# High parts of two feed-forward weights made by five GpSimd DMAs, and a new order of work on every engine

### Which function is being tuned?

```python
x = x + jnp.tanh(g_xattn[0]) * _L0_xattn_ref(_layernorm(x, axis=-1), ctx_1024, Wq, Wk, Wv, Wskip)
x = x + jnp.tanh(g_ffn[0]) * _L0_ffn_ref(_layernorm(x, axis=-1), c1_w, c2_w, w1, w2t)

# _L0_ffn_ref, DIM 512, INTER 1792, SPARSITY 32, RANK 16
inter = xf @ c1_w.T @ c2_w.T
blk = inter.reshape(B * T, INTER // SPARSITY, SPARSITY)
idx = jnp.argmax(blk, axis=-1) + jnp.arange(0, INTER, SPARSITY)
h = jax.nn.relu(jnp.einsum('bkm,bm->bk', w1[idx], xf))
out = jnp.einsum('bk,bkm->bm', h, w2t[idx])
```

### What does the change do?

Chunks 2 to 13 of w1's high part and all 14 of w2's no longer come from ScalarE or GpSimd instructions. Five DMAs that GpSimd issues read the same float32 data from DRAM again and round it on the way. In tile 2 the products A and v are made in three passes over 128 columns, as tile 1's are, so that VectorE has two subtractions fewer to add up. The lists of all engines are reordered; of these the early part is shown.

```diff
-    POOL_BOTH = (2, 3)
+    W1_HI = ((2, 4), (4, 8), (8, 14))
+    W2_HI = ((0, 4), (4, 14))
...
+            def load_w1_hi(n):
+                ks = slice(*W1_HI[n])
+                nc.gpsimd.dma_start(w1T_hi[:, ks, :], w1T[:, ks, :]).then_inc(s_w1_hi[n], 16)
+
+            def load_w2_hi(n):
+                ks = slice(*W2_HI[n])
+                nc.gpsimd.dma_start(w2_hi[:, ks, :], w2[:, ks, :]).then_inc(s_w2_hi[n], 16)
...
             def w2_low(k):
-                pool.wait_ge(w2_hi_ready, k + 1)
+                pool.wait_ge(s_w2[k // 2], 16)
+                pool.wait_ge(s_w2_hi[run_of(W2_HI, k)], 16)
...
             up_low(1)
-            c2_low()
+            load_w1_hi(0)
             normalise(0, 0)
+            load_w1_hi(2)
             normalise(0, 1)
             normalise(1, 0)
-            w1_high(2)
+            x_rstd_step(2)
+            load_w2_hi(0)
+            load_w1_hi(1)
+            normalise(1, 1)
+            c2_low()
+            ctx_low(2)
+            up_low(2)
+            mean1(3)
             w1_low(0)
...
             PT_high(1, 0)
             w1_high(1)
-            tanh_gates()
-            w1_high(4)
+            c2_high()
+            up_high(2)
+            mean(3)
             PT_high(1, 1)
...
+            x_up(2)
             PT_low(0, 1)
-            x_stats_step(2)
-            inv_sums(1, 1)
             PT_low(1, 0)
             x2_step(0)
             PT_low(1, 1)
-            x_up(2)
+            AV_low(2)
             xf_step(0)
             x2_step(1)
-            AV_low(2)
+            xfT_low(0)
             xf_step(1)
-            w1_low(8)
-            xfT_low(0)
-            xfT_low(1)
             row_max(2, 0)
             row_max(2, 1)
+            t_low(0)
+            xfT_low(1)
+            w1_low(8)
...
             def AV_low(t):
                 dve.wait_ge(AV_hi_ready, t + 1)
                 A_rest(t)
-                if t == 1:
+                if t <= 2:
                     v_rest(t).then_inc(AV_lo_ready, 1)
                     return
...
+            AV(2)
             xattn(1)
-            AV(2)
-            turn_xf(0)
             keep_busy(4)
             keep_busy(4)
-            keep_busy(4)
-            turn_xf(1)
+            turn_xf(0)
             energy(2)
             low_rank(0)
+            turn_xf(1)
+            keep_busy(4)
+            inter(0, 0)
             low_rank(1)
             HT(0, 0)
-            inter(0, 0)
-            HT(0, 1)
             inter(1, 0)
             turn_probs(2, 0)
-            HT(0, 2)
+            HT(0, 1)
```

More of the change, by code:

```diff
@@ L238, in flamingo_gated_layer @@
         s_w2 = [sem(f"w2_{n}_in") for n in range(STEPS)]
+        s_w1_hi = [sem(f"w1_hi_{n}_in") for n in range(len(W1_HI))]
+        s_w2_hi = [sem(f"w2_hi_{n}_in") for n in range(len(W2_HI))]
         s_first = [sem(f"first{n}_turned") for n in range(FIRSTS)]
@@ L340, in pool_chunks, with run_of @@
             return sum(1 for j in range(k + 1) if j in POOL_CHUNKS)
-        def act_chunks(k):
-            return sum(1 for j in range(k + 1) if j not in POOL_BOTH)
+        def run_of(runs, k):
+            return next(n for n, (first_k, end) in enumerate(runs) if first_k <= k < end)
         def three_passes(ps, lhs_hi, lhs_lo, rhs_hi, rhs_lo, start=True, stop=True):
@@ L527, in _ @@
             up_low(1)
-            c2_low()
+            load_w1_hi(0)
             normalise(0, 0)
+            load_w1_hi(2)
             normalise(0, 1)
             normalise(1, 0)
-            w1_high(2)
+            x_rstd_step(2)
[6 more added lines that the diff above has]
+            mean1(3)
             w1_low(0)
-            normalise(1, 1)
+            rstd2_step(0)
+            zero_t()
             c1_low()
[L536 to L539, removed]
+            w1_low(1)
             rstd2_step(1)
-            w1_low(1)
-            zero_t()
-            w1_high(3)
+            rstd1_step(3)
             w1_low(2)
+            normalise(2, 0)
             w1_low(3)
+            normalise(2, 1)
             w1_low(4)
-            mean1(3)
-            normalise(2, 0)
             w1_low(5)
+            ctx_low(3)
+            w1_low(6)
             w2_low(0)
-            w1_low(6)
-            normalise(2, 1)
+            w2_low(1)
             w1_low(7)
-            rstd1_step(3)
-            w2_low(1)
+            load_w2_hi(1)
+            up_low(3)
+            hT_low(0, 0)
+            hT_low(0, 1)
+            mean1(4)
+            rstd2_step(2)
             w2_low(2)
@@ L558, in _ @@
             w2_low(4)
[L559 to L562, removed]
             w2_low(5)
-            up_low(3)
+            ctx_low(4)
+            hT_low(0, 2)
+            normalise(3, 0)
+            normalise(3, 1)
             w2_low(6)
+            hT_low(0, 3)
             w2_low(7)
             w2_low(8)
[L568 to L571, removed]
+            rstd1_step(4)
             w2_low(9)
-            normalise(3, 1)
+            rstd2_step(3)
+            hT_low(0, 4)
+            up_low(4)
             w2_low(10)
             w2_low(11)
-            hT_low(0, 4)
+            w2_low(12)
             hT_low(0, 5)
[L578 to L582, removed]
+            w2_low(13)
             hT_low(0, 6)
-            w2_low(13)
             for p in range(1, NP):
@@ L606, in _ @@
                     normalise(b, 1)
+                if a + 2 < TILES:
+                    ctx_low(a + 2)
                 hT_low(p, 2)
@@ L615, in _ @@
                 hT_low(p, 6)
+                if a + 2 < TILES:
+                    up_low(a + 2)
         @block.scalar
@@ L759, in c1_high @@
                                      ).then_inc(c1_hi_ready, 1)
+            G_high()
             ctx_high(0)
-            G_high()
+            ctx_high(1)
+            WT_high()
             tanh_table()
-            WT_high()
-            ctx_high(1)
+            tanh_gates()
             up_high(0)
+            c1_high()
             A0_high()
             w1_high(0)
-            c1_high()
             v0_high()
@@ L794, in _ @@
-            w2_high(0)
             xfT_high(0)
+            centre(3)
+            t_high(0)
             xfT_high(1)
-            t_high(0)
             exps(2, 0)
             t_high(1)
-            w1_high(10)
             exps(2, 1)
+            ctx_high(3)
             PT_high(2, 0)
[L803 to L808, removed]
             PT_high(2, 1)
+            norm1(3)
+            up_high(3)
@@ L810, in _ @@
             relu(0, 0)
-            norm1(3)
             relu(0, 1)
-            w2_high(5)
-            w2_high(6)
+            relu(0, 2)
+            hT_high(0, 0)
+            hT_high(0, 1)
+            relu(0, 3)
             mean(4)
[L816 to L824, removed]
-            xfT_high(2)
-            w2_high(8)
@@ L827, in _ @@
-            w2_high(9)
+            ctx_high(4)
+            AV_high(3)
+            xfT_high(2)
+            centre(4)
+            hT_high(0, 2)
+            exps(3, 0)
+            exps(3, 1)
+            hT_high(0, 3)
+            PT_high(3, 0)
             relu(0, 4)
-            AV_high(3)
             relu(0, 5)
-            hT_high(0, 2)
-            hT_high(0, 3)
-            exps(3, 0)
             t_high(2)
[L835 to L838, removed]
@@ L839, in _ @@
             PT_high(3, 1)
[L840 to L842 removed]
             hT_high(0, 4)
[L844 removed]
+            norm1(4)
             hT_high(0, 5)
[L846 to L847 removed]
             up_high(4)
             xfT_high(3)
[L850 removed]
             AV_high(4)
             t_high(3)
+            relu(0, 6)
+            relu(1, 0)
+            hT_high(0, 6)
             exps(4, 0)
             exps(4, 1)
[L855 removed]
@@ L883, in _ @@
                 hT_high(p, 2)
+                relu(p, 3)
                 if p < NP - 1:
@@ L886, in _ @@
                     exps(b, 1)
[L887 to L891, removed]
+                if a + 2 < TILES:
+                    ctx_high(a + 2)
                 if p < NP - 1:
@@ L894, in _ @@
                     PT_high(b, 1)
+                    t_high(a)
+                hT_high(p, 3)
+                relu(p, 4)
+                relu(p, 5)
                 hT_high(p, 4)
                 if a + 2 < TILES:
+                    AV_high(a + 2)
                     norm1(a + 2)
-                    up_high(a + 2)
-                    AV_high(a + 2)
                 if p < NP - 1:
@@ L902, in _ @@
                 relu(p, 6)
-                hT_high(p, 5)
+                if a + 2 < TILES:
+                    up_high(a + 2)
                 if p < NP - 1:
                     t_high(b)
+                hT_high(p, 5)
                 hT_high(p, 6)
+                if a + 2 < TILES:
+                    exps(a + 2, 0)
                 if p < NP - 1:
@@ L1095, in _ @@
             inv_sums(0, 1)
+            row_max(1, 1)
             inv_sums(1, 0)
-            row_max(1, 1)
+            x_stats_step(2)
             PT_low(0, 0)
```

(120 more changed lines are left out.)

87 lines of the change are left out of this document (28 added, 59 removed).

### What does the profiler show before the change?

One profiled execution on the slowest core, in us unless ns is written; L12 is line 12 of the kernel. 1 busy time (PEld: TensorE's weight loads), 2 busy tenths in 40 slices (PEclk: granted clock), 3 DMA queues, 4 the chain that ended last, 5 costly groups with the idle time before them and its releaser, 6 DMA issues.

```text
span 231.6 us, 4016 instructions
## 1 busy us (share of the span) xinstructions
PE 224.0 (97%) x1450; PEld 197.7 (85%) x1452; DVE 167.5 (72%) x302; ACT 114.0 (49%) x327; POOL 112.8 (49%) x131
## 2 busy tenths in 40 slices
PE   7799799999999999999999999999999999999995
PEld 2566599998878989899988899899988899999994
DVE  2969979999979867798578596798667666592612
ACT  3898775966764637377533237455521312132220
POOL 4687979999787716233740406222720402240240
PEclk9999999999999999999999999999999999999999
DMA  6989994211100103210201013110200022201102
GB/s 190 400 281 263 410 399 80 45 23 25 22 12 11 27 0 113 27 23 0 48 0 23 0 25 113 24 23 4 45 3 11 13 45 93 45 14 34 23 0 91
DMA packets 21331, 17.54 MB, mean 76 GB/s; under 512 B 16320, under 2 KB 17344, under 8 KB 21312
## 3 DMA queue, kind: packets, MB, share of 16 engines
q1 hardware_dynamic: 20880, 17.03, 24.7%
q10 hardware_dynamic: 432, 0.26, 0.5%
HBM read 11.29 MB, written 2.33 MB: 59 GB/s over the span
## 4 chain that ended last, share of the span: by engine, by line
PE 90%; DVE 4%; DMA 2%; ACT 1%; POOL 1%; issue 1%; DVEq 0%
PE ffn L347 12%; PE ffn L348 12%; PE ffn L349 12%; PE HT L347 11%; PE HT L349 11%; PE HT L348 11%; PE in L1333 3%; PE att L1280 3%; PE att L347 3%; PE att L349 3%; PE att L348 3%; PE in L1317 2%; DMA rows<-in_x 2%; PE att L1297 2%; PE att L1293 1%; PE att L1292 1%
## 5 line engine op out<-in xcount | busy, mean ns | idle before, releaser
L510 POOL TENSOR_TENSOR hT_lo<-h,hT_hi 128x512 fp32r<-128x512 f32 x28 | 36.4, 1303 | 60.6 <-ACT hT_hi L716 60.5
L347 PE MATMUL HT<-xfT,w1T_hi 128*128 128x256 f32 x208 | 58.9, 283 | 0.0
L348 PE MATMUL HT<-xfT,w1T_hi 128*128 128x256 f32 x208 | 58.7, 282 | 0.0
L349 PE MATMUL HT<-xfT,w1T_lo 128*128 128x256 f32 x208 | 58.6, 282 | 0.0
L347 PE MATMUL ffn<-w_hi,hT_hi 128*128 128x512 f32 (+1 forms) x112 | 43.0, 384 | 0.0
L348 PE MATMUL ffn<-w_lo,hT_hi 128*128 128x512 f32 (+1 forms) x112 | 42.6, 380 | 0.0
L349 PE MATMUL ffn<-w_hi,hT_lo 128*128 128x512 f32 (+1 forms) x112 | 42.6, 380 | 0.0
L348 PEld LDWEIGHTS HT<-xfT,w1T_hi 128*128 128x128 f32 x208 | 39.1, 188 | 0.4
L347 PEld LDWEIGHTS HT<-xfT,w1T_hi 128*128 128x128 f32 x208 | 39.1, 188 | 0.4
L349 PEld LDWEIGHTS HT<-xfT,w1T_lo 128*128 128x128 f32 x208 | 39.3, 189 | 0.0
L1032 DVE TENSOR_TENSOR_SCAN first<-doubling,in 128x512 bf16<-128x512 bf16 (+1 forms) x32 | 34.7, 1085 | 0.8
(11 more groups left out here) (192 smaller groups left out, 423.5 us busy)
## 6 DMA issues: line engine op xcount, KB each, us to landing
w_raw<-in_w1T SPq DMA_DIRECT2D x7, 512.0 KB, 6.1
w_raw<-in_w SPq DMA_DIRECT2D x7, 512.0 KB, 9.6
out<-rows SPq DMA_DIRECT2D x7, 256.0 KB, 2.0
rows<-in_x SPq DMA_DIRECT2D x1, 1024.0 KB, 13.9
c_rep<-c_rows SPq DMA_DIRECT2D x8, 112.0 KB, 3.5
rows<-in_x SPq DMA_DIRECT2D x2, 256.0 KB, 4.0
rows<-in_x SPq DMA_DIRECT2D x1, 512.0 KB, 8.4
firstT<-first SPq DMA_TRANSPOSE x32, 2.4
```

Of the source, the lines that this page charges most:

```text
L347: nc.tensor.matmul(ps, lhs_hi, rhs_hi, start=start, stop=False)
L348: nc.tensor.matmul(ps, lhs_hi, rhs_lo, start=False, stop=False)
L349: return nc.tensor.matmul(ps, lhs_lo, rhs_hi, start=False, stop=stop)
L510: nc.gpsimd.tensor_tensor(hT_lo[:, m % 2, :], h[:, m % 2, :], hT_hi[:, m % 2, :].bitcast(f32), ALU.subtract).then_inc(hT_lo_ready, 1)
```

### How fast was the old version?

| | |
|---|---|
| median of 3 runs | 234.57 us |
| the profiled execution | 233.46 us |
| its span | 231.6 us |
| TensorE (PE) busy | 224.0 us, 97% |
| VectorE (DVE) busy | 167.5 us, 72% |
| ScalarE (ACT) busy | 114.0 us, 49% |
| GpSimd (POOL) busy | 112.8 us, 49% |
| rounding of w2 on ScalarE | 14 instructions, 8.1 us |
| rounding of w1 on ScalarE | 12 instructions, 7.1 us |
| first product of the feed-forward part | 30.33 us |

### What was predicted before the run?

TensorE was taken to bound the kernel from its first feed-forward product at 30.33 us. Minus 1 us in attention, plus 1.5 us for copies, plus 0.3 us: 234.57 + 0.8 = about 235.4 us, range 231.8 to 240.5.

### What happened to the run time?

Run time went up by 5.1%.

The changed kernel takes 246.24 us (median of 4; 245.53 to 246.90) where the kernel before, on the same chip, takes 234.68 us: ratio 1.0506, 95% interval 1.0480 to 1.0533. It is 11.6 us slower. The profiled spans are 245.1 and 231.6 us, 13.5 us apart.

What follows compares the result with a forecast made beforehand.

Steps and rivals of the forecast that it cites:

- The side (slightly slower): Whole kernel: 235.4 us against 234.57 us; chances faster by over 1% 0.27, within 1% 0.38, slower by over 1% 0.35.
- That TensorE bounds the kernel from its first feed-forward product on, and that roundings taken from ScalarE and GpSimd bring nothing there: From 30.33 us on: TensorE hardly waits, its product count stays, and freeing ScalarE and GpSimd frees engines that are not the limit.
- Minus 1 us in the attention part: Ahead of 30.33 us: VectorE loses two subtractions of about 0.3 us and GpSimd work between normalisations, winning perhaps 1 us.
- c2's copies at about 29.7 us, with 1 to 2 us for traffic: Before the inter step: split ready at about 20.4 us, copies there at about 29.7 us undisturbed, plus 1 to 2 us lateness.
- That the 6.8 MB of extra reads fit before they are needed, with 0.3 us for it: After the copies: engines have room, 39 GB/s from 40 us, so reads mostly fit; small wait possible at w1's chunks 4 to 7.
- The strongest way to the other side, copies by 28 us and 232.2 us: Ahead of feed-forward: copies land by 28 us, attention gains its 1.15 us wait and half the filling, giving 232.2 us.

### Why was the prediction wrong?

The forecast was 235.4 us, in a range of 231.8 to 240.5 us; measured were 246.24 us against 234.68 us. The side (slightly slower) was right, the size was not: 0.8 us were forecast and 11.6 us came.

**The main cause.** There is not one but two. The new orders without GpSimd's weight DMAs, with the roundings left on ScalarE, take 241.89 us, ratio 1.0313: 7.1 us. The DMAs on top of them bring it to 246.24 us: 4.4 us more. The DMAs put alone into the old orders cost more than that, 248.65 us (ratio 1.0611, 14.6 us more than the kernel before on that chip) where the last of them is kept away from the transposing DMAs and 260.6 to 275.8 us where it is not. So the two prices do not add up, and the split into 7.1 and 4.4 us holds for this order of taking them. In the changed kernel's trace the two meet in one place, a 7.1 us wait of TensorE for c2's copies: the orders make c2's way through DRAM start late, and the DMAs in flight slow its first step, the write of c2's rows, behind which the first copy is issued after 7.4 us instead of 2.2 us.

**That TensorE bounds the kernel from its first feed-forward product on, and that roundings taken from ScalarE and GpSimd bring nothing there: held.** Nothing was gained behind that point: the part from the first feed-forward product to the last took 198.35 us before, all of it busy, and 201.1 us after.

**Minus 1 us in the attention part: wrong sign.** Tile 1's transposition came at 31.07 us instead of 27.45 us, 3.6 us later. The forecast summed VectorE's and GpSimd's steps and did not ask what TensorE's clock would do. With two unread products moved from ahead of A0 and c1's rounding moved ahead of A0's, TensorE idled 1.24 us instead of 0.30 us before the first energy step and was at a granted clock of 0.50 from 10 to 14 us, its level of 1.2 GHz. With those two moves undone the clock was full for 30 us, the first feed-forward product came 2.6 us earlier and the kernel took 244.37 us, 1.9 us less. But even then tile 1's transposition came at 27.75 us, 0.3 us later than before the change: at the full clock the gain was still not there, although the change takes more from VectorE than the forecast's two subtractions of 0.3 us. What it takes from tile 2 is three additions, 0.88 us in the trace of the kernel before. The Trainium skill, "TensorE: Matmul & The Clock Gate", What's actually happening, says that the throttled clock is the default and that activity releases it. The trace agrees in part: the clock was 0.50 behind the 1.24 us idle and again from 38 to 42 us, in and behind the 7.1 us wait, and was 1.00 again from 16 us and from 44 us on; but the execution also begins at 1.00, with TensorE busy for 0.34 us of the first 2. One execution with the same two moves and c2 split early, in which TensorE idled 0.6 us there, kept the full clock, and with the new orders and no weight DMA it fell behind idles of 0.71 and 0.97 us, so how near to the edge the old list stood is open.

**c2's copies at about 29.7 us, with 1 to 2 us for traffic: this is the step that failed.** They were needed at 32.5 us and there at 39.6 us. Two terms were mis-sized. c2's split was put at 20.4 us and the write was issued at 23.51 us, since tile 1's last normalisation ended at 22.80 us and not at 19.8 us. That is the half clock: with the two early moves undone it ended at 19.47 us and the write was issued at 20.18 us, though GpSimd's DMA issues of 0.74 and 0.54 us stood right in front of it there too. And the way through DRAM was put at 9.3 us plus 1 to 2 us; it took 16.1 us, and 10.4 us in the same orders without the weight DMAs, so the traffic cost 5.7 us, of which 5.2 us lie in the write of c2's rows. The forecast saw that the engines were full (368 GB/s) and priced that as little. When c2 was split early again, with the two moves undone, the copies started at 18 us and still landed at 36.8 us, the last after 15.3 us. When the DMAs were held on top of that until the copies were there, each copy took 3.2 us (median). The Trainium skill, "DMA: Bandwidth & Descriptors", Issuing engines are not separate DMA queues, says that DMAs of all issuing engines run on the same 16 DMA engines and interleave; the traces agree: with c2 split early and the weight DMAs in flight, a copy took 10.8 us (median) instead of 3.5 us before the change, and the window from 20 to 30 us moved 267 instead of 368 GB/s.

**That the 6.8 MB of extra reads fit before they are needed, with 0.3 us for it: wrong.** Moving the DMAs moved the wait. Held behind the copies they let w1's chunks 8 to 13 land at 37 us; VectorE stood 3.7 us in front of them and the kernel took 242.65 us. In the old orders, with the fifth DMA issued right behind the fourth, VectorE waited 7.9 us for raw chunks of w1 and GpSimd 5.7 us for rounded ones. The forecast read the 39 GB/s from 40 us on as room, but there was none: in the changed kernel the window from 40 to 50 us moved 407 GB/s. The extra bytes are only one part of that. The forecast did not see that SyncE's raw loads of w1's last chunks and of w2 stand behind c2's split in its list and move with it: in the new orders without any weight DMA of GpSimd, the engines moved nothing from 14 to 20 us and 265 GB/s from 40 to 50 us, where it was 39 GB/s.

**The strongest way to the other side, copies by 28 us and 232.2 us: not seen.** With the weight DMAs held behind the copies these did land by 28 us, and the time was 242.2 us, and 242.7 us with two small GpSimd steps moved ahead; its other condition, a gain in the attention part, was seen in no run.

**What stays open.** Of the 7.1 us of the new orders without the weight DMAs, 3.5 us lie ahead of the first feed-forward product (33.81 against 30.33 us; 1.2 us of them the wait for the copies, with the half clock in the rest) and 3.7 us behind it. Waits add up to 2.5 us of the latter; the other 1.2 us have no wait in the profile, and which of the reordered steps carries them was not tried. Nor was it tried how much of the 7.1 us comes from where that kernel puts ScalarE's 26 roundings, or from SyncE's raw loads, which wait behind c2's split. That the collision with the transposing DMAs makes the step from 249 us to 260 to 276 us was shown by moving one DMA; why the queues slow each other so much was not. With c2 split early three of four executions took 258 to 266 us; none of the three was profiled.

### What carries over to other kernels?

A rounding moved from an engine to a DMA is not free: it reads the data a second time, and where the DMA engines are full in the stretch that matters, it delays every other transfer in it, a small one that is waited for most of all. Count the bytes due by the first heavy product, not the average over the span, and look at which small transfers with a waiter are in flight. Before moving a step that an engine's list waits for, look at what that list issues behind it: here the late split of c2 also held back ten raw loads. Taking work from engines that are not the limit won nothing here, and an order of work that keeps TensorE's clock up ahead of its main part is part of what the kernel does.

### What did the runs show of the hardware?

With a transposing DMA and a large casting DMA in flight together, both came nearly to a stop in the profiled execution: 52 to 102 GB/s at a counted share of over 2, the transpose 39.8 us to land instead of 2.4, the cast 38.0 us for 2.5 MB; the same cast issued ahead of the transposes left the slowest transpose at 11.3 us. With plain loads in flight and no casting DMA, in the new orders, the slowest transpose took 9.3 us, and from 45 to 50 us the engines moved 132 GB/s at a share of 1.20.

A VectorE step was stretched while GpSimd worked. In the first run with the weight DMAs held behind c2's copies, the normalisation of 128x512 that takes 0.55 us elsewhere in the same trace took 2.62 us, and ended 0.3 us after GpSimd's run of steps did (VectorE's line, then GpSimd's):

```profile
26.86 2.62 DVE L976 TENSOR_SCALAR xf<-rows,mv,rstd 128x512 f32<-128x512 f32 x1 [3.36 <-POOL rstd L467]
...
31.94 0.55 DVE L976 TENSOR_SCALAR xf<-rows,mv,rstd 128x512 f32<-128x512 f32 x1
```
```profile
26.76 0.53 POOL L526 MEMSET t_parts<- 128x512 f32 x1
27.24 0.72 POOL L500 TENSOR_TENSOR c1T_parts<-c_raw,c1T_parts 128x256 fp32r<-128x256 f32 x1
27.93 1.25 POOL L495 TENSOR_TENSOR w1T_lo<-w_raw,w1T_hi 128x512 fp32r<-128x512 f32 x1
```

The Trainium skill, "SBUF — State Buffer", Who interferes with whom, says that VectorE in its two-port modes and GpSimd lock each other out for whole instructions. These rows fit that, with VectorE's step lasting through three GpSimd steps; no run was made to test it.
